# Value cache chunks: all 32 in the stage of keys and values, one behind each tile

## Chip, cores and metric

The kernel runs on one core of a Trainium2 chip. Its time is the time of one execution on the device in microseconds, the median of several; lower is better. A profiled execution of the same kernel gives its span (first to last instruction) and the record of every engine.

## What is computed

One block of a model, on 32 sequences of 32 tokens with 512 features (1024 tokens). Three parts follow each other:

1. a conditioned encoder and a bidirectional state-space block (at the start of the span);
2. attention with 32 query heads, 8 key heads and a paged cache, as below;
3. a feed-forward part with a top-8 memory.

```python
q = einsum('bsd,ed->bse', x, Wq); k = einsum(.., Wk); v = einsum(.., Wv)
q = rope(rmsnorm(q), pos); k = rope(rmsnorm(k), pos)
kc = k_cache[block_table]; vc = v_cache[block_table]     # 64 pages of 32 positions, 8 heads x 128
k_all = concatenate([kc, k]); v_all = concatenate([vc, v])
scores = where(valid, q @ k_all * SCALE, -1e30); probs = softmax(scores)
o = probs @ v_all;  out = o @ Wo
```

## The kernel before

Each fp32 product is made of three fp16 products: an operand is split into a high half (an fp16 cast) and a low half (the fp32 value minus the high half). So the value cache (64 pages, 2048 rows of 1024 numbers) has to be split once too, and written to a tensor in HBM, `vc16_s`, from which the attention loads its pages. This is cut into 32 chunks of 128 rows by 512 numbers (256 KB each). For chunk c:

- ScalarE does `cache_high(c)` (L927): it waits for the landing of the chunk and for the store of chunk c-3, casts the chunk (L930), issues the load of chunk c+3 (`cache_load`, L920) and the store of chunk c-1 (`cache_store`, L925).
- GpSimd does `cache_low(c)` (L650): it waits for the cast and subtracts (L652).

`cache_load(c+3)` waits until chunk c-1 is subtracted, as it reuses its landing buffer; `cache_store(c-1)` waits for the same. Both waits are ScalarE's own and hold up what stands behind them in its order. Landing buffers: 4 (`LAND`), split buffers: 3 (`OUT16`).

The work around it is tiled by 128 tokens by 512 columns. The stage of keys and values has 32 tiles, 16 of keys and 16 of values, in a written order: k0 k1 k2 v0 k3 v1 k4 ... v12 k15 v13 v14 v15 (`KV_ORDER`). Each engine walks over that order with its own program:

- TensorE: 12 matmuls for a tile into one of four PSUM banks (L1845); behind a key tile n the four transposes of key tile n-3 (L1859), which wait for GpSimd's scaled tile. A tile needs its bank read by the tile four back.
- ScalarE, key tile: squares (L901, L903), a square root for the tile before (L908), the cast of a turned key tile (L913). Value tile: the cast of the projected tile (L943), and behind eight of them (v2, v3, v6, v7, v10, v11, v14, v15) the high half of half a weight block (L816). Then the chunk.
- VectorE, key tile: the three products of `rotate` (L1414, L1417) into `ab`, which wait for the squares, a sum, a reciprocal, the low half of a turned tile (L1430). Value tile: its low half (L1435), and behind the same eight the low half of the weights (L1255).
- GpSimd, key tile: adds the two products (L665), scales the tile before (L659, `scale_key`). Then the chunk.
- The SP queue stores the split values and keys and loads the weights. ScalarE's first query tile waits for the first key store (`k_s<-stage`), as its squares are written over the stored buffer.

Then come four turns of 16 query tiles, where ScalarE and GpSimd have the same kind of work. In the first turn, each second tile has a chunk. Behind the first turn ScalarE issues the store of chunk 31, waits for all the stores and begins to load pages of the key cache, which take the same buffers.

The program of before has a chunk behind each value tile and each even key tile (24 in this stage) and behind each even query tile of the first turn (8).

Of the kernel before, what the change touches and what calls it, by code (L numbers as in the profile page):

```python
# [85 lines left out]
KTILES, VTILES, QTILES = 16, 16, 16  # L86
# [30 lines left out]
def encoder_attention_memory(nc, t):  # L117
    with ExitStack() as ctx:
# [232 lines left out]
        def after(eng, sem, value):  # L351

            if not isinstance(value, int) or value > 0:
                eng.wait_ge(sem, value)
# [249 lines left out]
        def _(pool):  # L604
# [45 lines left out]
            def cache_low(c):  # L650
                pool.wait_ge(s_vch, c + 1)
                pool.tensor_tensor(vcut[c % OUT16][:, 1, :], vland[c % LAND], vcut[c % OUT16][:, 0, :],  # L652
                                   ALU.subtract).then_inc(s_vcl, 1)

            def scale_key(n):
                pool.wait_ge(s_kr2, n + 1)
                pool.wait_ge(s_add, n + 1)
                x = heads(ab[:, n % 4, 0, :])
                pool.tensor_tensor(x, x, bc(kms[:, n, :], 2, [P, REP, D]), ALU.mult).then_inc(s_kn, 1)  # L659

            chunk = 0
            for kind, n in KV_ORDER:
                if kind == "k":
                    pool.wait_ge(s_ab, n + 1)
                    pool.tensor_tensor(ab[:, n % 4, 0, :], ab[:, n % 4, 0, :], ab[:, n % 4, 1, :], ALU.add).then_inc(s_add, 1)  # L665
                    if n >= 1:
                        scale_key(n - 1)
                elif n == 13:
                    scale_key(KTILES - 1)
                if kind == "v" or n % 2 == 0:  # L670
                    cache_low(chunk)
                    chunk += 1

            def page_row(b, n, count):
                return nc.values_load_multi_w_load_instructions(
# [3 lines left out]
            def copy_page(b, par, n, page=None):  # L679
                page = page_number(pool, b, n) if page is None else page  # L680
                pool.tensor_copy(kring[:, par, n, :], KT[:, ds(page * (HK * S), HK * S)]).then_inc(s_kc, 1)  # L681

            def pool_queries(i, pages=False):
                for n in range(QTILES):
                    pool.wait_ge(s_ab, KTILES + QTILES * i + n + 1)
                    pool.tensor_tensor(ab[:, n % 4, 0, :], ab[:, n % 4, 0, :], ab[:, n % 4, 1, :], ALU.add).then_inc(s_add, 1)  # L686
                    if pages:
                        pc = QTILES * (i - 1) + n
                        pool.wait_ge(s_kh, pc + 1)
                        pool.tensor_tensor(K16[:, ds(2 * pc, 2), 1, :], vo[:, n % 4, :].rearrange("p (a n) -> p a n", a=2),  # L690
                                           K16[:, ds(2 * pc, 2), 0, :], ALU.subtract).then_inc(s_kl, 1)
                    if isinstance(i, int) and i == 0 and n % 2 == 0:
                        cache_low(KTILES + VTILES // 2 + n // 2)
                    if isinstance(i, int) and i == QTURNS - 1:
                        if n == 0:

                            pool.wait_ge(s_kl, PAGES // 2 + 4)
                            pool.memset(vnew[:, :, :, :, :], 0.0).then_inc(s_vz, 1)
                        if n == QTILES - 6:
                            pool.wait_ge(s_pj, KTILES + VTILES + QTURNS * QTILES - 8)  # L700
                            pool.wait_ge(s_ids, 32)
                        if n >= QTILES - 6:
                            k = n - QTILES + 6
                            for c in range([0, 3, 6, 9, 12, 14][k], [3, 6, 9, 12, 14, 16][k]):
                                copy_page(0, 0, c)

            pool_queries(0)
            with pool.Fori(1, 3) as i:
                pool_queries(i, pages=True)
# [55 lines left out]
        def _(act):  # L765
# [139 lines left out]
            def key_rms(n):  # L905
                act.wait_ge(s_red, n + 1)
                act.wait_ge(s_sq, 3 * n + 3)
                act.activation(kms[:, n, :], kms[:, n, :], ACT.Sqrt, bias=eps_qk[:, :], scale=1.0 / D).then_inc(s_kr1, 1)  # L908
# [8 lines left out]
            def cache_load(c):  # L917
                after(act, s_vcl, c - LAND + 1)
                r, n = cache_rows(c)
                act.dma_start(vland[c % LAND], vrows[r, n]).then_inc(s_land[c % LAND], 16)  # L920

            def cache_store(c):
                act.wait_ge(s_vcl, c + 1)
                r, n = cache_rows(c)
                act.dma_start(vc16_s[r, :, n], vcut[c % OUT16]).then_inc(s_vout[c % OUT16], 16)  # L925

            def cache_high(c):  # L927
                act.wait_ge(s_land[c % LAND], 16 * (c // LAND) + 16)
                after(act, s_vout[c % OUT16], 16 * (c // OUT16))
                act.activation(vcut[c % OUT16][:, 0, :], vland[c % LAND], ACT.Copy).then_inc(s_vch, 1)  # L930
                if c + 3 < CHUNKS:
                    cache_load(c + 3)
                if c >= 1:
                    cache_store(c - 1)
# [10 lines left out]
            chunk = 0  # L945
            for kind, n in KV_ORDER:
                if kind == "k":
                    act.wait_ge(s_pj, K_AT[n] + 1)
                    if n >= 2:
                        act.wait_ge(s_red, n - 1)  # L950
                    squares(ksq[n % 2], K_AT[n], kms[:, n, :])
                    if n >= 1:
                        key_rms(n - 1)
                    if n >= 3:
                        key_high(n - 3)
                else:
                    value_high(n)
                    if n == 13:
                        key_rms(KTILES - 1)
                    if n >= 14:  # L960
                        key_high(n - 1)
                    if (kind, n) in SPLITS_AT:
                        w, h = SPLITS_AT[kind, n]
                        split_weights(w, (KV_SLOTS + (1, 2))[w], h)
                if kind == "v" or n % 2 == 0:
                    cache_high(chunk)
                    chunk += 1
            key_high(KTILES - 1)
            act.wait_ge(s_kst, 32)

# [19 lines left out]
            def act_queries(i, pages=False):  # L990
                if pages:
                    for n in range(3):
                        load_pages(QTILES * (i - 1) + n, n)
                for n in range(QTILES):
                    at = QTILES * i + n
                    act.wait_ge(s_pj, KTILES + VTILES + at + 1)
                    if at >= 2:
                        act.wait_ge(s_red, KTILES + at - 1)
                    squares(qsq[n % 2], n, qss[:, at, :])
                    if at == LASTQ + 1:  # L1000
                        query_norms(0, LASTQ)
                    if at >= 2:
                        query_high((at - 2) // QTILES, (at - 2) % QTILES)
                    slot = 4 + 2 * i + n // WTILES
                    if n % WTILES in (1, 2) and 5 < slot + 1 < len(WSLOTS):
                        split_weights(slot + 1, 1 + (slot + 1) % 2, n % WTILES - 1)
                    if pages:
                        pc = QTILES * (i - 1) + n
                        act.wait_ge(s_land[n % 4], 16 * CHUNKS // LAND + 64 * (i - 1) + 16 * (n // 4) + 16)
                        act.activation(K16[:, ds(2 * pc, 2), 0, :], vo[:, n % 4, :].rearrange("p (a n) -> p a n", a=2),  # L1010
                                       ACT.Copy).then_inc(s_kh, 1)
                        if n + 3 < QTILES:
                            load_pages(pc + 3, n + 3)
                    if isinstance(i, int) and i == 0 and n % 2 == 0:
                        cache_high(KTILES + VTILES // 2 + n // 2)

                    if isinstance(i, int) and i == QTURNS - 1 and n == WTILES + 1:
                        act.wait_ge(s_kst, 32)
                        act.wait_ge(s_qst[0], 16 * (HK - 1))
                        act.wait_ge(s_qst[1], 16 * (HK - 1))  # L1020
                        act.dma_start(kring16[:, 0, NPP].rearrange("p l n -> p (l n)"), k16_s[0]).then_inc(s_in[0], 16)
                        act.dma_start(q16[:, 0, 0:EARLY].rearrange("p g l n -> p g (l n)"), q16_s[0, :, 0:EARLY]).then_inc(s_in[0], 16)
# [1166 lines left out]
```

## Time and profile before

| | |
|---|---|
| median of 3 runs | 1217.68 us (1215.63 to 1218.72) |
| profiled execution | 1214.39 us |
| its span | 1212.6 us |
| its mean granted TensorE clock | 0.989 |
| TensorE, VectorE, ScalarE, GpSimd busy | 1176.1, 865.3, 735.4, 658.8 us |
| stage of keys and values in the span | about 170 to 266 us |
| first query turn | about 266 to 311 us |

The stretch from 170 to 311 us is where the change lies; the attention over the pages follows from 461 us on. PE is TensorE's matmuls, DVE VectorE, ACT ScalarE, POOL GpSimd; ACTq is ScalarE's sequencer where it issues a DMA. A granted clock of 1.00 is 2.4 GHz.

### The profile page before, as it was taken

Reading aid. Unit: us, or ns where it says so; the run is one execution under the profiler, and the core shown is the slowest. Engines: PE = TensorE matmul, PEld = TensorE weight load, DVE = VectorE, ACT = ScalarE, POOL = GpSimd, SP = SyncE. Lnnn points to the kernel's source line nnn. Section 1 sums busy time; section 2 is a strip of 40 time slices with the busy share of each in tenths; the row PEclk is TensorE's granted clock in tenths of the full one; section 3 lists DMA queues with packets and bytes.
Section 4 is the critical chain, followed back from the end, with each engine's and each line's share of the span. In section 5 each row is a group of like instructions: output and inputs, shape, how many; then the busy total and the mean of one; then the engine's idle time right before and its main releaser. Section 6 shows DMA issues by size and latency. Waiting matters only on the chain.

```text
span 1212.6 us, 32708 instructions
## 1 busy us (share of the span) xinstructions
PE 1176.1 (97%) x9575; PEld 766.9 (63%) x9575; DVE 865.3 (71%) x1910; ACT 735.4 (61%) x1701; POOL 658.8 (54%) x1093
## 2 busy tenths in 40 slices
PE   9999999999999997999999999999999989999998
PEld 3456654445555554888888888888888864444444
DVE  4587966768788887888888888888888865242327
ACT  2555546656677645777777777777777764231222
POOL 6300047766788755787777778777777720000020
PEclk9999899999999997999999999999999999999999
DMA  6100126697676538678877777777777779744001
GB/s 183 64 1 1 35 96 227 212 314 226 216 229 201 155 99 216 186 212 209 217 208 209 210 207 207 214 211 207 212 209 206 209 212 316 196 115 131 1 1 70
DMA packets 153310, 207.56 MB, mean 171 GB/s; under 512 B 16673, under 2 KB 107169, under 8 KB 152994
## 3 DMA queue, kind: packets, MB, share of 16 engines
q1 hardware_dynamic: 134706, 180.96, 53.2%
q10 hardware_dynamic: 18544, 25.86, 6.4%
q8 instruction: 30, 0.49, 0.2%
q14 instruction: 30, 0.25, 0.1%
HBM read 154.33 MB, written 52.43 MB: 171 GB/s over the span
## 4 chain that ended last, share of the span: by engine, by line
PE 79%; POOL 7%; DVE 6%; issue 3%; ACT 2%; DMA 1%; POOLq 1%; ACTq 0%; SPq 0%; DVEq 0%
PE psum L1935 14%; PE psum L1964 14%; PE psum L2015 14%; PE psum L1845 10%; PE psum L1949 10%; POOL KT L652 2%; PE psum L1967 2%; PE psum L1859 2%; PE psum L1947 2%; POOL ab L665 2%; PE psum L1681 1%; PE psum L1673 1%; POOL ab L659 1%; PE psum L1937 1%; DMA k_s<-stage 1%
## 5 line engine op out<-in xcount | busy, mean ns | idle before, releaser
L1515 DVE CUSTOM_DVE_ANT_0 prob<-psum,mask,nrow 128x544 f32<-128x544 f32 x256 | 199.5, 780 | 88.4 <-PE psum L1937 85.7
L1845 PE MATMUL psum<-w,x 128*128 128x512 f16 x1128 | 256.2, 379 | 1.0 <-issue 1.0
L716 POOL TENSOR_SCALAR prob<-prob,ri 128x544 f32<-128x544 f32 x256 | 185.0, 723 | 105.4 <-DVE ri L1522 95.8
L1051 ACT ACTIVATE phi<-psum 128x512 f16<-128x512 f32 (+1 forms) x256 | 166.2, 650 | 106.0 <-PE psum L1949 106.0
L1935 PE MATMUL psum<-kring,q 128*128 128x512 f16 x768 | 223.6, 382 | 5.3 <-DMA q<-q_s 2.4
L1964 PE MATMUL psum<-phi,vring 128*128 128x128 f16 x2048 | 206.7, 219 | 1.7 <-DVE plo L1528 1.7
L1528 DVE TENSOR_TENSOR plo<-psum,phi 128x512 f16<-128x512 f32 (+1 forms) x256 | 193.6, 757 | 13.1 <-ACT phi L1051 5.0
L1043 ACT ACTIVATE prob<-prob,mx 128x544 f32<-128x544 f32 x256 | 191.7, 749 | 11.6 <-DVE mx L1515 5.0
L681 POOL COPY kring<-KT 128x256 f32 x512 | 189.2, 401 | 14.1 <-issue 6.6
L1964 PE MATMUL psum<-plo,vring 128*128 128x128 f16 x1024 | 184.7, 219 | 0.0
L1845 PEld LDWEIGHTS psum<-w,x 128*128 128x128 f16 x1128 | 110.3, 98 | 117.0 <-issue 1.2
L2015 PE MATMUL psum<-wo,o 128*128 128x512 f16 x768 | 166.9, 379 | 2.7 <-DVE o L1571 2.7
L1964 PEld LDWEIGHTS psum<-phi,vring 128*128 128x128 f16 x2048 | 168.2, 98 | 1.9 <-ACT phi L1051 1.9
L1949 PE MATMUL psum<-pkb,prob 128*128 128x128 f32 x1024 | 158.8, 278 | 0.7 <-POOL prob L716 0.7
L1937 PE MATMUL psum<-kring,q 128*128 128x32 f16 x768 | 137.3, 179 | 0.0
L2015 PEld LDWEIGHTS psum<-wo,o 128*128 128x128 f16 x768 | 75.1, 98 | 91.9 <-issue 2.9
L1949 PEld LDWEIGHTS psum<-pkb,prob 128*128 128x128 f32 x1024 | 114.4, 142 | 16.3 <-POOL prob L716 1.5
L1935 PEld LDWEIGHTS psum<-kring,q 128*128 128x128 f16 x768 | 75.1, 98 | 69.7 <-issue 4.6
L686 POOL TENSOR_TENSOR ab<-ab 128x512 f32<-128x512 f32 x64 | 81.2, 1269 | 51.6 <-DVE ab L1417 50.3
L761 POOL TENSOR_TENSOR x2T<-x2T,hT 128x4096 f32<-128x4096 f32 x1 | 8.8, 8821 | 181.2 <-DVE hT L1583 181.2
L1964 PEld LDWEIGHTS psum<-plo,vring 128*128 128x128 f16 x1024 | 100.2, 98 | 1.4
L1414 DVE TENSOR_TENSOR ab<-psum,tabs 128x512 f32<-128x512 f32 x80 | 55.0, 688 | 55.0 <-ACT stage L903 31.5
(294 smaller groups left out, 1913.6 us busy)
## 6 DMA issues: line engine op xcount, KB each, us to landing
vring<-vc_s SPq DMA_DIRECT2D x512, 128.0 KB, 3.0
q_s<-stage SPq DMA_DIRECT2D x16, 1024.0 KB, 5.4
o_s<-oring SPq DMA_DIRECT2D x32, 512.0 KB, 2.6
q<-q_s SPq DMA_DIRECT2D x31, 512.0 KB, 3.2
oland<-o_s SPq DMA_DIRECT2D x8, 1792.0 KB, 11.8
KT<-in_vc ACTq DMA_DIRECT2D x32, 256.0 KB, 3.1
vc_s<-KT ACTq DMA_DIRECT2D x32, 256.0 KB, 3.7
wland<-in_wqT SPq DMA_DIRECT2D x8, 1024.0 KB, 5.5
```

The source lines that it names most:

```text
L681: pool.tensor_copy(kring[:, par, n, :], KT[:, ds(page * (HK * S), HK * S)]).then_inc(s_kc, 1)
L716: pool.tensor_scalar(prob[:, slot, :], prob[:, slot, :], ri[:, slot:slot + 1], PSCALE, ALU.mult, ALU.mult).then_inc(s_pn, 1)
L1043: act.activation(prob[:, slot, :], prob[:, slot, :], ACT.Exp, bias=mx[:, slot:slot + 1], scale=-1.0, accum_out=rs[:, slot:slot + 1]).then_ ...
L1051: act.activation(phi[:, half, LC * u:LC * u + LC + P * u], turned(u), ACT.Copy).then_inc(s_ph, 1)
L1515: dve.tensor_tensor_reduce(out=prob[:, slot, :], in0=score(k), in1=mask[:, k // 8 % 2, :], scale=nrow[:, k // 8 % 2, group(k):group(k) + 1 ...
L1528: dve.tensor_tensor(plo[:, half, at], turned(u), phi[:, half, at], ALU.subtract).then_inc(s_pl, 1)
L1845: mm = pe.matmul(out, lhsT=lhsT, rhs=rhs, start=(k == 0 and a + b == 0), stop=(k == KC - 1 and a == 1))
L1935: pe.matmul(s[:, 0:LC].rearrange("p (a c) -> p a c", c=S), lhsT=q, rhs=kring16[:, par, 0:NPP, l, S * g:S * g + S], start=m == 0, stop=m == 2)
L1937: mm = pe.matmul(s[:, LC:LK], lhsT=q, rhs=kring16[:, par, NPP, l, S * g:S * g + S], start=m == 0, stop=m == 2)
L1949: mm = pe.transpose(bank(4 + u)[:, P * c:P * c + P], prob[:, slot, P * c:P * c + P], G("ident"))
L1964: pe.matmul(o, lhsT=vring[:, par, c, l, D * g:D * g + D], rhs=part[:, half, at], start=(c == 0 and l == 0 and part is phi), stop=False)
L2015: mm = pe.matmul(bank(m), lhsT=o16[:, par, a, r, P * m:P * m + P], rhs=wo16[:, par, b, r, :], start=first and par + r + n == 0, stop=last ...
```

## The change

Every tile of the stage of keys and values gets a chunk, odd key tiles too, which makes 32; the first query turn has none. The work done for a chunk is the same, and so are its buffers and waits.

```diff
@@ gpsimd, stage of keys and values
-                if kind == "v" or n % 2 == 0:
-                    cache_low(chunk)
-                    chunk += 1
+                cache_low(chunk)
+                chunk += 1
@@ gpsimd, pool_queries
-                    if isinstance(i, int) and i == 0 and n % 2 == 0:
-                        cache_low(KTILES + VTILES // 2 + n // 2)
@@ scalar, stage of keys and values
-                if kind == "v" or n % 2 == 0:
-                    cache_high(chunk)
-                    chunk += 1
+                cache_high(chunk)
+                chunk += 1
@@ scalar, act_queries
-                    if isinstance(i, int) and i == 0 and n % 2 == 0:
-                        cache_high(KTILES + VTILES // 2 + n // 2)
```

## Rows read from the trace of the kernel before

**Rows 1.** The page, busy time of TensorE: us, share, instructions.

```profile
PE 1176.1 (97%) x9575; PEld 766.9 (63%) x9575; DVE 865.3 (71%) x1910; ACT 735.4 (61%) x1701; POOL 658.8 (54%) x1093
```

**Rows 2.** TensorE's timeline: start us, us, engine, line, operation; idle before.

```profile
208.69 5.34 PE L1845 MATMUL psum<-w,x 128*128 128x512 f16 x24
...
213.87 0.60 PE L1859 MATMUL psum<-pkb,ab 128*128 128x128 f32 x4
...
221.08 5.34 PE L1845 MATMUL psum<-w,x 128*128 128x512 f16 x24 [0.99 <-issue]
...
269.36 0.66 PE L1859 MATMUL psum<-pkb,ab 128*128 128x128 f32 x4 [2.85 <-POOL ab L686]
```

**Rows 3.** The chain of waits in the stage of keys and values.

```profile
213.09 3.22 POOL KT L652 x2
...
255.25 10.39 DMA k_s<-stage
```

**Rows 4.** ScalarE's timeline from key tile 8 to 10.

```profile
208.46 0.28 ACT L901 ACTIVATE vo<-psum 128x128 f32<-128x128 f32 x1 [1.47 <-PE psum L1845]
...
212.92 0.62 ACT L930 ACTIVATE KT<-KT 128x512 f16<-128x512 f32 x1
...
214.24 0.33 ACTq L920 DMA_DIRECT2D KT<-in_vc  x1
...
215.26 0.28 ACT L901 ACTIVATE vo<-psum 128x128 f32<-128x128 f32 x1 [1.72 <-issue]
...
219.69 0.28 ACT L901 ACTIVATE vo<-psum 128x128 f32<-128x128 f32 x1 [0.53 <-PE psum L1845]
```

**Rows 5.** GpSimd's timeline at key tile 8.

```profile
210.82 1.26 POOL L665 TENSOR_TENSOR ab<-ab 128x512 f32<-128x512 f32 x1 [0.78 <-DVE ab L1417]
...
213.04 3.26 POOL L652 TENSOR_TENSOR KT<-KT 128x512 f16<-128x512 f32 x2
```

**Rows 6.** VectorE's timeline: rotate of key tile 8, three weight splits.

```profile
196.59 1.93 DVE L1255 SCALAR_TENSOR_TENSOR w<-wland,w 128x1024 f16<-128x1024 f32 x1
...
210.00 0.75 DVE L1417 TENSOR_TENSOR ab<-psum,tabs 128x256 f32<-128x256 f32 x2
...
213.06 2.23 DVE L1255 SCALAR_TENSOR_TENSOR w<-wland,w 128x1024 f16<-128x1024 f32 x1 [0.25 <-ACT w L816]
...
257.05 1.23 DVE L1255 SCALAR_TENSOR_TENSOR w<-wland,w 128x1024 f16<-128x1024 f32 x1
```

**Rows 7.** GpSimd's timeline, the chunk beside the split of 196.59.

```profile
197.39 2.15 POOL L652 TENSOR_TENSOR KT<-KT 128x512 f16<-128x512 f32 x1
```

**Rows 8.** ScalarE's timeline, squares of key tiles 3, 5, 15, query tile 0.

```profile
182.39 0.28 ACT L901 ACTIVATE vo<-psum 128x128 f32<-128x128 f32 x1 [3.49 <-issue]
...
192.80 0.28 ACT L901 ACTIVATE vo<-psum 128x128 f32<-128x128 f32 x1 [1.59 <-issue]
...
250.37 0.28 ACT L901 ACTIVATE vo<-psum 128x128 f32<-128x128 f32 x1 [2.58 <-issue]
...
265.67 0.28 ACT L901 ACTIVATE stage<-psum 128x128 f32<-128x128 f32 x1 [3.14 <-DMA k_s<-stage]
```

**Rows 9.** Windows of 5 us: PE, PEld, DVE, ACT, POOL busy, clock, DMA share, GB/s.

```profile
260.00:265.00 5.00, 5.00 (x25) 2.24 (x23) 2.72 (x4) 2.03 (x3) 1.68 (x1) 1.00 1.05 342
```

**Rows 10.** Windows, TensorE's busy time and granted clock.

```profile
220.00:225.00 5.00, 4.01 (x20) 1.82 (x20) 3.73 (x8) 2.90 (x9) 4.68 (x4) 1.00 0.73 214
...
456.00:458.00 2.00, 0.66 (x4) 1.00 0.63 177
...
460.00:462.00 2.00, 2.00 (x10) 0.50 0.00 0
```

**Rows 11.** The chain of waits in the query turns.

```profile
303.31 2.60 PE psum L1845 x12
...
310.72 2.45 DMA vc_s<-KT
...
328.72 2.59 PE psum L1845 x12
```

## Prediction

> **What bounds the kernel now.** The page first: TensorE is busy for 97% of the span, so time is lost only where it comes to stand still [rows 1]. The change touches the stage of keys and values (170 to 266 us) and the first query turn behind it, so I read the chain of waits there, then each engine's own timeline. In TensorE's timeline a pair of tiles (one of values, one of keys) lasts 5.62 us: 24 matmuls from 208.69, four transposes from 213.87, 0.44 to the next pair at 214.31; one pair is held up by 0.99 us, and after the third query tile there is a hole of 2.85 us, until VectorE, then GpSimd have summed the first query tile [rows 2]. The chain shows why: the store of the key halves lands at 265.65, 10.39 us after its issue, and ScalarE's squares of the first query tile wait for it [rows 3].
>
> So TensorE sets this stage. But the chain runs over it in GpSimd's instructions: add, scale, cache_low, again and again [rows 3]. ScalarE's timeline has the reason, and it is the number on which everything rests. Call K(n) the time at which ScalarE starts its squares of key tile n. K(8) is 208.46 and K(9) is 215.26: 6.80 us apart, more than TensorE's 5.62. K(10) is 219.69: only 4.43 later [rows 4]. All pairs do this in turn. Key tile 8 is even and brings a chunk, tile 9 doesn't; two such pairs last 11.23 us, which is twice TensorE's 5.62. The pair with two chunks is too long for TensorE, the pair with one gives it back.
>
> **Why a pair with two chunks lasts 6.80 us.** It is a ring of waits across three engines [rows 4 to 6], read from K(8)=208.46. Squares end about 209.35. VectorE's three products of rotate follow, until 210.75. GpSimd adds from 210.82, then scales, and does cache_low of the key tile's chunk from 213.04 to 214.2. ScalarE meanwhile is in the value tile: its cast of the next chunk starts at 212.92, and then it must issue the load of chunk c+3. cache_load waits until chunk c-1 is subtracted, and c-1 is the key tile's chunk. Load at 214.24, then the store of chunk c-1, then the next squares at 215.26. No step of this ring is TensorE's. With no chunk on the key tile, c-1 is an older chunk, done before, and the ring is open. Six pairs of before have two chunks; three last 6.80 to 6.81 us and three (such as K(6), K(10), K(14)) 7.06 to 7.09, where VectorE came 0.3 us late from a weight split.
>
> **What the change does, part by part.**
>
> *It closes the ring in every pair.* Each key tile now has a chunk, so from K(3) to K(15) all 12 pairs have two. ScalarE's lag is no longer given back. What hides it: TensorE may be four tiles ahead (four banks). From the end of a key tile to the tile that needs its bank again are 8.65 us of its work (5.62 + 0.44 + 2.59), and the products end 2.3 us behind K, so 6.35 us of lag are free. They are soon used: before, ScalarE is already 1.4 us behind at K(9).
>
> *Pairs with a weight split get longer still.* Behind value tiles 2, 3, 6, 7, 10 and 11 both engines split half a weight block. In before, VectorE's part behind value tile 6 starts at 213.06 and GpSimd's cache_low at 213.04: GpSimd was first by 0.02 us. The opposite order is seen in the pair from K(5)=192.80, where VectorE's split (196.59) was issued during GpSimd's scale: it lasted 1.93 us instead of the 1.23 of the one at 257.05, with no GpSimd at its start, and cache_low behind it took 2.15 instead of 1.16, ending at 199.54, that is K(5)+6.74 [rows 6 to 8]. Once ScalarE is behind and the value tile is ready, it evacuates the value tile 2.1 us after K instead of 3.0 to 3.2, so VectorE has its split ready at about K+3.8, during scale: the pattern of K(5). Then cache_low of the key's chunk ends at K+6.74, and with 1.06 us of issue behind it (213.04+1.16 to 215.26) the pair lasts 7.8, long enough that the split no longer delays the next rotate: the other six pairs I take at 6.8. From below: GpSimd always wins, 6.8. I take 7.8, as the lagging order is that of the row at 196.59.
>
> The Trainium skill ("SBUF — State Buffer", on the shared port pair) says that VectorE with two SBUF inputs and GpSimd lock the pair for a whole instruction, and that whoever starts first keeps it. By that rule the six pairs cost 6 x 1.0 us if VectorE is first, nothing if GpSimd is. The rows above agree with it.
>
> *The beginning.* K(0) is as before. Key tile 1 now has a chunk, which stands in GpSimd's queue ahead of the add and the chunk of key tile 2, and ScalarE's load behind value tile 0 waits for just that chunk. One cache_low more, 1.16 us: K(3) comes 1.1 us later than its 182.39 [rows 8]. The wait at key tile 2 for chunk 1 lies ahead of it in the same queue and adds nothing.
>
> *The sum of the stage.* K(3) to K(15): 6 pairs x 6.8 + 6 pairs x 7.8 = 87.6 us. Before: 250.37 - 182.39 = 67.98 [rows 8]. K(15) is late by 1.1 + 87.6 - 68.0 = 20.7 us. The lag goes through in full: the free 6.35 us only let TensorE run ahead to the queries, where it must wait for the first summed query tile, three tiles on.
>
> *The end of the stage.* ScalarE's last work and the key store hang on K(15). Before, the squares of the first query tile came at 265.67 = K(15)+15.3, with the DMA engines full (share 1.05, 342 GB/s) [rows 9]. Now the last three tiles (chunks 29 to 31) load no chunk, where before each still loaded one. One to two loads of 0.25 MB are gone from under the key store: 0.5 MB / 342 GB/s = 1.5 us at most, 0.7 at least. I take 1.1. Late by 19.6.
>
> *TensorE's clock.* Before, the hole ahead of the first turned query is 2.85 us and the clock stays at full. Now TensorE is ahead and needs only the bank of value tile 14 for query tile 2; by the same durations that is free at K(15)+7.6, so it ends this tile at +10.2. It then waits for the squares (+14.2) and, as before, 3.7 us more (265.67 to 269.36), +17.9: a hole of 7 to 8 us. From 456 to 458 us TensorE was busy 0.66 of 2 us, and in 460 to 462 the granted clock was 0.50, 1.2 GHz [rows 10]. A few microseconds at half clock with full work behind the hole cost half their length: 0 if the clock doesn't fall, 2 from such a stretch of 4 us. I take 1, as the hole is longer than that of 2.85 us and about as empty as the stretch at 456. A second hole is at value tile 8, which needs the weight half that is split behind value tile 7; it costs nothing, as ScalarE's ring, not TensorE, is the bound there.
>
> *Removed from the first query turn.* Eight casts, eight subtracts and 16 DMA issues. The chain there is TensorE's, tile behind tile 3.03 us apart, until 305.9 [rows 11], so 0. At its end the chain is GpSimd's subtract of chunk 31, its store from 310.72 (2.45 us), and only then the page loads of turn 1. Now chunk 31 is long subtracted, but cache_store(31) still stands behind the turn: it is issued when ScalarE is through its last tile, about 310.3. Gain 0.4; the bound above is the 1.2 us that TensorE loses between 303.31 and 328.72 (25.41 us for eight tiles of 3.03).
>
> **Sum:** 20.7 - 1.1 + 1.0 - 0.4 = +20.2 us. The profiled execution took 1214.39 us (span 1212.6 and 1.8 around it), 3.3 under the median of 1217.68. The difference is carried over: 1237.9.
>
> **Rivals.**
> - *No collisions:* the ring closes but GpSimd keeps the port first, as at 213.04. All pairs 6.8: 20.2 - 6 = +14.2, 1232. For it: three of the three two-chunk pairs with a split went so before. Against: in them ScalarE waited for TensorE at the value tile, which it won't do any more. 0.20.
> - *A shorter ring:* the wait for chunk c-1 is partly met ahead, and the excess of a closed pair over TensorE's is half of 1.2 us. Without collisions, 14.2 - 12 x 0.6 = +7, 1225 (1221 to 1229). Nothing in the rows speaks for it. 0.10.
> - *More than the ring:* the store of a chunk must have landed before the cast three chunks on, which a full DMA queue can delay; and the clock: TensorE now idles 1.2 to 2.2 us in each pair. In 220 to 225 it was busy 4.01 of 5 us and the clock stayed full [rows 10]. If it does fall and the idle time vanishes in slow matmuls, or landings come late, some pairs get 1 to 2 us longer: 1243 to 1252. 0.11.
> - *Faster:* the ring's 1.2 us per pair is hidden if ScalarE's casts and issues can be done while TensorE is at work, because the removed query chunks were the real burden. This decides if a closed pair lasts at most 5.9 us. Then the hole of 2.85 us shrinks, as the key store lands earlier, the 1.2 us at the turn's end go too: up to -4, 1213.6. Against it stand six pairs of 6.8 and more. 0.03; the same with the hole left, 1216 to 1220: 0.04.
>
> **How the numbers follow.** The forecast, both ring and collisions: 0.52, alone 1234 to 1242. With 0.20 + 0.10 + 0.11 + 0.07 beside it. The range from 1227 to 1245 leaves out the hidden cases (0.07), most of the shorter ring (0.08) and the worse part of the longer (0.05): 2 in 10. A measurement of this kernel can tell 0.3%, 3.7 us. Faster 0.03, same 0.04, slower 0.93.
>
> **What would show it.** In the profile after: distances of the squares of key tiles all at 6.8 or 7.8, none at 4.4; behind value tiles 3, 7 and 11, and likely 2, 6 and 10, a cache_low of 2.15 us that holds the key's chunk; TensorE waiting 1.2 to 2.2 us in each pair from key tile 7 on; a hole of 7 to 8 us ahead of the first turned query; from there the same pace as before. Wrong would be the prediction if two-chunk pairs turn out below 6, or if the lag at K(15) doesn't reach the first turned query.

## The result, and the profile after

| | before | after |
|---|---|---|
| median (4 runs each) | 1216.76 us | 1235.54 us (1233.76 to 1237.99) |
| ratio, 95% interval | 1 | 1.0141 (1.0114 to 1.0169) |
| profiled execution | 1214.39 us | 1234.88 us |
| its span | 1212.6 us | 1233.1 us |

The change made the kernel slower, by 18.8 us in the medians and by 20.5 us in the two profiled executions. (The ratio on record, 1.0141, is lower than the plain quotient of the two medians, 1.0154; 1.41% of 1216.76 us is 17.2 us.) The forecast was 20.2 on the profiled one, 1237.9 for the median. Line numbers of the kernel after lie lower: L898 is L901 of before, L917 and L922 are L920 and L925, L927 is L930, L1249 is L1255.

ScalarE's timeline of the kernel after, the start of the squares of key tiles 3, 5, 8, 9, 10 and 15 and of query tile 0 (columns as in [rows 4]):

```profile
183.69 0.28 ACT L898 ACTIVATE vo<-psum 128x128 f32<-128x128 f32 x1 [2.50 <-PE psum L1839]
...
198.48 0.28 ACT L898 ACTIVATE vo<-psum 128x128 f32<-128x128 f32 x1 [3.78 <-issue]
...
219.88 0.28 ACT L898 ACTIVATE vo<-psum 128x128 f32<-128x128 f32 x1 [3.30 <-issue]
...
227.65 0.28 ACT L898 ACTIVATE vo<-psum 128x128 f32<-128x128 f32 x1 [3.74 <-issue]
...
235.45 0.28 ACT L898 ACTIVATE vo<-psum 128x128 f32<-128x128 f32 x1 [3.75 <-issue]
...
271.58 0.28 ACT L898 ACTIVATE vo<-psum 128x128 f32<-128x128 f32 x1 [0.42 <-issue]
...
285.58 0.28 ACT L898 ACTIVATE stage<-psum 128x128 f32<-128x128 f32 x1
```

No pair gives anything back: K(8) to K(9) is 7.77 us and K(9) to K(10) is 7.80, where before it was 6.80 and 4.43 [rows 4]. The twelve distances from K(3) to K(15) are 6.97, 7.82, 7.79, 6.79, 6.82, 7.77, 7.80, 6.80, 6.80, 7.79, 7.78 and 6.96. K(15) is 21.2 us later than before [rows 8]. Where ScalarE stood, the view has "issue": its sequencer is in the middle of issuing a load and a store, which had waited for GpSimd.

The ring itself, in the same timeline, from the cast of the value tile's chunk to the squares of key tile 9:

```profile
223.26 0.65 ACT L927 ACTIVATE KT<-KT 128x512 f16<-128x512 f32 x1
226.63 0.33 ACTq L917 DMA_DIRECT2D KT<-in_vc  x1
227.00 0.55 ACTq L922 DMA_DIRECT2D vc_s<-KT  x1
```

The cast begins 3.4 us before the load that stands behind it is issued. GpSimd's timeline says what the load waited for: scale, then the two subtracts, of which the first is the key tile's.

```profile
222.24 1.27 POOL L665 TENSOR_TENSOR ab<-ab 128x512 f32<-128x512 f32 x1 [2.31 <-DVE ab L1411]
223.47 1.04 POOL L659 TENSOR_TENSOR ab<-ab,kms 128x512 f32<-128x512 f32 x1
224.47 3.24 POOL L652 TENSOR_TENSOR KT<-KT 128x512 f16<-128x512 f32 x2
```

The load goes out at 226.63, just when the first subtract is done. 3.24 us for two subtracts is one of 1.16 and one that was held up by 1 us, by VectorE's part of the weight split, as the row of 197.39 was [rows 7]. VectorE's timeline has that split 0.8 us ahead of the subtract:

```profile
223.66 1.93 DVE L1249 SCALAR_TENSOR_TENSOR w<-wland,w 128x1024 f16<-128x1024 f32 x1
```

TensorE's timeline of the kernel after, its four largest stalls in the stage, and the first turned query:

```profile
208.70 4.07 PE L1839 MATMUL psum<-w,x 128*128 128x512 f16 x12 [2.09 <-DVE ab L1411]
...
233.46 7.21 PE L1839 MATMUL psum<-w,x 128*128 128x512 f16 x24 [8.04 <-issue]
...
269.30 0.66 PE L1853 MATMUL psum<-pkb,ab 128*128 128x128 f32 x4 [3.13 <-POOL ab L659]
...
276.26 1.12 PE L1853 MATMUL psum<-pkb,ab 128*128 128x128 f32 x4 [3.72 <-POOL ab L659]
277.17 4.97 PE L1839 MATMUL psum<-w,x 128*128 128x512 f16 x12
...
290.19 0.60 PE L1853 MATMUL psum<-pkb,ab 128*128 128x128 f32 x4
```

At 208.70 it waits for a bank. At 233.46 it has waited 8.04 us for the weights of value tile 8, whose second half is split behind value tile 7; from there to 266 us it has no wait at all. At 269.30 and 276.26 it waits for GpSimd's scaled key tiles 13 and 14. The last row is the first turned query, at 290.19: 20.8 us later than 269.36 of [rows 2], and with no idle time before it. From there the delay hardly changes: the span ends 20.5 us later.

The granted clock in the windows of the kernel after, TensorE's rows alone (busy time and count, clock, DMA share, GB/s):

```profile
206.00:208.00 2.00, 0.61 (x3) 1.00 0.96 362
208.00:210.00 2.00, 1.30 (x6) 0.99 0.94 252
210.00:212.00 2.00, 2.00 (x6) 0.50 1.06 384
...
226.00:230.00 4.00, 0.00 (x0) 1.00 0.46 140
230.00:234.00 4.00, 0.54 (x2) 0.56 0.55 189
234.00:238.00 4.00, 4.00 (x13) 0.59 0.83 251
238.00:242.00 4.00, 4.00 (x22) 1.00 1.00 332
...
274.00:278.00 4.00, 1.74 (x6) 0.60 0.76 247
278.00:282.00 4.00, 4.00 (x12) 0.54 1.04 342
```

It fell to its lower level, 1.2 GHz, three times: soon behind the wait that ends at 208.70, and already within the waits that end at 233.46 and 276.26. TensorE worked at that level for about 3, 4 and 5 us; value tile 15 took 4.97 us instead of 2.75. The first two fell into a stretch where ScalarE's ring, not TensorE, was the bound: the pairs there last 7.8 and 6.8 us as elsewhere.

### The profile page after: what moved, and what is told of

Same layout as the page of the kernel before. It is cut to its first block, busy times and chain, and to the rows that moved or that the text cites. A ratio compares the mean times of both kernels' runs of the same rounds, so it can differ in the third digit from the quotient of the medians.

```text
span 1233.1 us, 32708 instructions
## 1 busy us (share of the span) xinstructions
PE 1184.6 (96%) x9575; PEld 770.1 (62%) x9575; DVE 865.4 (70%) x1910; ACT 735.4 (60%) x1701; POOL 657.2 (53%) x1093
## 4 chain that ended last, share of the span: by engine, by line
PE 80%; POOL 6%; DVE 5%; issue 4%; DMA 2%; ACT 2%; SPq 1%; POOLq 1%; ACTq 0%; DVEq 0%
PE psum L1958 13%; PE psum L2009 13%; PE psum L1929 13%; PE psum L1839 13%; PE psum L1943 9%; POOL KT L652 2%; PE psum L1961 2%; PE psum L1853 2%; PE psum L1941 2%; DMA vc_s<-KT 2%; POOL ab L665 1%; PE psum L1675 1%; PE psum L1667 1%; POOL ab L659 1%; PE psum L1931 1%
## 5 line engine op out<-in xcount | busy, mean ns | idle before, releaser
L1839 PE MATMUL psum<-w,x 128*128 128x512 f16 x1128 | 262.1, 385 | 11.2 <-issue 8.0
L680 POOL COPY kring<-KT 128x256 f32 x512 | 189.2, 402 | 14.2 <-issue 6.6
```

What stands on the lines that cost most here:

```text
L1839: mm = pe.matmul(out, lhsT=lhsT, rhs=rhs, start=(k == 0 and a + b == 0), stop=(k == KC - 1 and a == 1))
```

## The experiments

Nine kernels were run, in three groups (1 to 3 and 5; 4, 6, 8 and 9; 7), each group with its own runs of the kernel before on the same chip. The ratios are to those; the medians of the kernel before were 1217.38, 1216.79 and 1218.70 us, so differences of 2 us between groups say nothing.

| kernel | median | ratio, 95% interval |
|---|---|---|
| GpSimd's subtract ahead of the add | 1215.84 | 0.9982 (0.9952 to 1.0013) |
| ring opened by buffers and a later store | 1217.01 | 0.9988 (0.9963 to 1.0013) |
| more landing buffers only | 1229.02 | 1.0111 (1.0067 to 1.0155) |
| later store only | 1236.90 | 1.0155 (1.0119 to 1.0191) |
| small weight splits | 1232.27 | 1.0121 (1.0080 to 1.0162) |
| half of the odd key tiles | 1229.24 | 1.0092 (1.0062 to 1.0122) |
| after, squares apart | 1235.52 | 1.0140 (1.0102 to 1.0178) |
| open ring, early last store | 1214.66 | 0.9976 (0.9949 to 1.0003) |
| the same, squares apart | 1212.56 | 0.9968 (0.9949 to 0.9987) |

The theory is a ring of waits from ScalarE over VectorE and GpSimd back to ScalarE. The rival is plainer: 32 chunks in one stage are more work than ScalarE has time for there.

**1. One order on GpSimd.** In the kernel after, a key tile's chunk is subtracted ahead of that tile's add, not behind its scale.

```diff
             for kind, n in KV_ORDER:
+                if kind == "k":
+                    cache_low(chunk)
+                    chunk += 1
                 if kind == "k":
                     pool.wait_ge(s_ab, n + 1)
...
-                cache_low(chunk)
-                chunk += 1
+                if kind == "v":
+                    cache_low(chunk)
+                    chunk += 1
```

> The changed kernel with one order altered: on GpSimd, a key tile's chunk is subtracted ahead of the add and scale of that tile, not behind them. Buffers, waits, ScalarE's program and all work are those of the changed kernel. Theory (a ring of waits): the load behind the value tile then waits for a subtract that is done by K+3.3 instead of K+5.8, the ring is open, key tiles' squares are 5.6 us apart and the time falls to 1213 to 1218 us, a ratio to the kernel before of 0.997 to 1.001. Rival (ScalarE's amount of work, 32 casts and 64 DMA issues in one stage, is the bound): nothing changes, 1234 to 1238 us.

Measured 1215.84 us, ratio 0.9982 (0.9952 to 1.0013). ScalarE's program is to the letter that of the kernel after, so its amount of work is not the cause. In ScalarE's timeline of this kernel the squares of key tiles 8 and 9 start at

```profile
216.58 0.28 ACT L902 ACTIVATE vo<-psum 128x128 f32<-128x128 f32 x1 [0.42 <-issue]
...
221.75 0.27 ACT L902 ACTIVATE vo<-psum 128x128 f32<-128x128 f32 x1
```

5.2 us apart, and those of key tile 7 at 210.47: the two pairs together last 11.28 us, TensorE's pace. Single pairs still differ (that from K(10) lasts 6.81 us, the ones behind it 5.93 and 5.30), but K(3) to K(15) takes 68.3 us in all, where it was 68.0 before and 87.9 after.

**2. The ring opened on ScalarE's side.** GpSimd's order is left; there are more buffers, and the store goes one chunk later (that of chunk 30 then stands behind the first query turn, with that of chunk 31).

```diff
-LAND, OUT16 = 4, 3
+LAND, OUT16 = 8, 4
...
-                if c >= 1:
-                    cache_store(c - 1)
+                if c >= 2:
+                    cache_store(c - 2)
```

> The changed kernel with 8 landing buffers and 4 split buffers, and with the store of chunk c-2 instead of c-1 behind the cast of chunk c; GpSimd's order is that of the changed kernel. Theory (a ring of waits): neither load nor store waits for the key tile's own subtract, so the pairs fall to TensorE's 5.6 us and the time to 1213 to 1218 us. Rival (amount of work on ScalarE): 1234 to 1238 us, as the work is the same. Rival (contention among DMA transfers): also unchanged.

Measured 1217.01 us, 0.9988 (0.9963 to 1.0013). Same work, same bytes, other waits: the loss is gone here too. The squares of key tiles 8, 9 and 10 start at 208.81, 214.43 and 220.04, 5.62 and 5.61 us apart, and TensorE doesn't stand anywhere in the stage. Only the hole ahead of the first turned query is left, 3.70 us:

```profile
269.22 1.12 PE L1854 MATMUL psum<-pkb,ab 128*128 128x128 f32 x4 [3.70 <-POOL ab L685]
```

**3 and 4. Which of the two waits?** The load and the store each wait for the same subtract. Each was relieved alone: first the landing buffers (`LAND` 8, `OUT16` 3), then the store (`LAND` 4, `OUT16` 4, `cache_store(c - 2)`).

> The changed kernel with 8 landing buffers instead of 4 and nothing else. The load of chunk c+3 no longer waits for the subtract of chunk c-1, but the store of chunk c-1 right behind it does. Theory (either wait closes the ring): 1233 to 1237 us, pairs of key tiles still 6.8 and 7.8 us, at most 0.3 us a pair shorter as the load's issue goes ahead. Rival (the landing buffers are what is short): 1214 to 1220 us.

> The changed kernel with the store put off by one chunk (c-2 behind the cast of chunk c, 4 split buffers), while the landing buffers stay 4 and the load of chunk c+3 still waits for the subtract of chunk c-1. Theory (either wait closes the ring, and load and store are both issued behind the one wait that is left): the pairs stay at 6.8 and 7.8 us, 1233 to 1238 us. Rival (the store's wait is the one that closes it): 1214 to 1220 us.

Buffers alone: 1229.02 us, 1.0111 (1.0067 to 1.0155). Store alone: 1236.90 us, 1.0155 (1.0119 to 1.0191). Neither opens the ring. The first was expected at 1233 to 1237 and came 4 us below that. In part I had the price of the load's issue too low, and the range was narrower than its own 0.3 us a pair allows. Its ScalarE timeline, key tiles 5 and 6:

```profile
197.71 0.55 ACTq L922 DMA_DIRECT2D vc_s<-KT  x1
198.36 0.28 ACT L898 ACTIVATE vo<-psum 128x128 f32<-128x128 f32 x1 [3.37 <-POOL KT L652]
...
205.13 0.55 ACTq L922 DMA_DIRECT2D vc_s<-KT  x1
205.78 0.28 ACT L898 ACTIVATE vo<-psum 128x128 f32<-128x128 f32 x1 [3.37 <-POOL KT L652]
```

That pair lasts 7.42 us, those without a split 6.42: each 0.37 us less than in the kernel after, which fits the load's issue (0.33 us and the gap behind it) gone out of the ring. Twelve pairs make 4.5 us, and the two profiled spans differ by 4.6. The medians differ by 6.5 us; where the other 2 us come from isn't shown (the runs of this kernel scatter from 1227.62 to 1240.38). Relieving the store alone gave nothing, as both issues then still stand behind the load's wait.

**5. The port.** In the kernel after, VectorE's part of four of the eight half blocks' splits (behind value tiles 6, 7, 10, 11) was cut to 16 columns of 512; the low halves of the other columns are not computed.

```diff
+                cols = slice(0, 16) if isinstance(n, int) and n in (3, 4) else slice(0, WCOLS)
-                dve.scalar_tensor_tensor(out=w16[:, par, 1, 2 * h:2 * h + 2], ...
+                dve.scalar_tensor_tensor(out=w16[:, par, 1, 2 * h:2 * h + 2, cols], ...
```

> The changed kernel with VectorE's part of the weight splits of two of the blocks (behind value tiles 6, 7, 10 and 11) cut from 512 to 16 columns; the low halves of the other columns stay as they were, so the computation is changed there. Theory (the port is locked): in four of the six long pairs GpSimd's subtract is no longer held up, they fall from 7.8 to 6.8 us, and the squares of key tile 15 come 4 us earlier: 1230 to 1233 us. Rival (the 7.8 us come from the waits or from ScalarE's own half of the split, not from the port): the pairs stay at 7.8 and the time at 1234 to 1238 us.

Measured 1232.27 us, 1.0121 (1.0080 to 1.0162), 3.3 us below the kernel after in the medians. The pair from K(9) lasts 6.81 us (226.65 to 233.46) instead of 7.80; that from K(5), whose split is whole, still 7.78. K(15) is at 267.50, 4.1 us earlier than in the kernel after. GpSimd's timeline at key tile 9:

```profile
230.24 1.04 POOL L659 TENSOR_TENSOR ab<-ab,kms 128x512 f32<-128x512 f32 x1
231.23 2.27 POOL L652 TENSOR_TENSOR KT<-KT 128x512 f16<-128x512 f32 x2
```

Two subtracts in 2.27 us where they took 3.25, though they wait for nothing that VectorE's split makes. So about 1 us of each long pair comes from VectorE's split, and ScalarE's own half of it, which is untouched here, costs nothing.

**6. Half of the change.** The kernel before, with a chunk behind the odd key tiles 1, 3, 5 and 7 too: the condition in both programs becomes

```diff
-                if kind == "v" or n % 2 == 0:
+                if kind == "v" or n % 2 == 0 or n < 8:
```

> The kernel before with a chunk also behind the odd key tiles 1, 3, 5 and 7 (28 chunks in the stage), the other four behind each fourth query tile. Theory: up to key tile 8 all is as in the changed kernel, 11.4 us late, and TensorE stands before value tile 8, whose weights are split behind value tile 7. From there pairs with one chunk again give ScalarE's lag back, but TensorE can't make up what it lost, apart from the hole of 2.85 us: plus 8 to 12 us, 1225 to 1229 us. Rival (the lag is fully given back by the later pairs and hidden by TensorE's free banks): 1217 to 1221 us.

Measured 1229.24 us, 1.0092 (1.0062 to 1.0122), at the upper edge of what was expected. The lag is not given back. Behind K(9) a pair of 3.39 us shows ScalarE catching up, but TensorE had already stood 8.05 us ahead of value tile 8 (234.55, before 221.08: 13.5 us late). ScalarE then waits for TensorE (a pair of 9.61 us), and the last pairs are as before (6.80, 4.43, 7.07). The hole at the first query stayed (2.89 us), since K(15) at 265.66 is 15.3 us late and the squares of the first query tile wait for the key store again, until 281.01. Half of the added chunks make two thirds of the loss, 0.92 of 1.41%.

**7. Is the key store on the path after?** In the kernel after, the squares of the first query turn were written to columns that nothing uses in that turn, so that they need not wait for the key store; that wait now stands behind the first turn.

```diff
+        qsq0 = [KT[:, KEEP0 + WCOLS * n:KEEP0 + WCOLS * n + WCOLS] for n in range(2)]
...
             key_high(KTILES - 1)
-            act.wait_ge(s_kst, 32)
...
-                    squares(qsq[n % 2], n, qss[:, at, :])
+                    squares((qsq0 if isinstance(i, int) and i == 0 else qsq)[n % 2], n, qss[:, at, :])
...
+            act.wait_ge(s_kst, 32)
             for i in range(1, 3):
                 act_queries(i, pages=True)
...
```

> The changed kernel, with the squares of the first query turn written to columns that nothing uses then, so that they don't wait for the first key store; ring and all else as in the changed kernel. Theory read from the trace of the changed kernel: there TensorE stood before the transposes of key tiles 13 and 15, which wait for GpSimd's scaled tiles, not ahead of the first turned query, so the key store is off the path: 1233 to 1237 us, at most 1 us below the changed kernel. Rival (the prediction's own step: the squares that wait for the key store set the first turned query): 1229 to 1233 us.

Measured 1235.52 us, 1.0140 (1.0102 to 1.0178), as the kernel after (1.0141). TensorE's timeline has the same two waits as after, ahead of the transposes of key tiles 13 and 14 (the expectation has 15 for the second, wrongly: value tile 14 is followed by the transposes of key tile 14):

```profile
270.74 0.66 PE L1855 MATMUL psum<-pkb,ab 128*128 128x128 f32 x4 [3.44 <-POOL ab L661]
...
277.65 0.66 PE L1855 MATMUL psum<-pkb,ab 128*128 128x128 f32 x4 [3.66 <-POOL ab L661]
278.14 2.75 PE L1841 MATMUL psum<-w,x 128*128 128x512 f16 x12
...
290.60 0.66 PE L1855 MATMUL psum<-pkb,ab 128*128 128x128 f32 x4 [1.50 <-POOL ab L687]
```

One thing differs: the granted clock stayed at 1.00 here, and value tile 15 took 2.75 us instead of 4.97. The first query is turned at 290.60, which is K(15)+17.6 (K(15) is 272.98 here), after a wait of 1.50 us for its sum. The squares of the first query tile, free of the key store, start at K(15)+13.9; in the kernel after it was K(15)+14.0.

**8 and 9. A version that beats both.** All 32 chunks stay in the stage, with the ring open on both sides (experiments 1 and 2 together), and the last two stores are issued at query tiles 1 and 2. The second kernel has the squares apart as well. The first text below is for the first kernel; its "same kernel" is the one that the second text describes.

> The same kernel, but with the squares of the first query turn where they were, so that they wait for the key store. Theory: the hole of 3 to 4 us ahead of the first turned query stays, only the end of the first turn gains: 1213 to 1217 us, ratio 0.997 to 1.000.

> All 32 chunks in the stage of keys and values with the ring open (8 landing and 4 split buffers, store of chunk c-2, GpSimd's subtract of a key tile's chunk ahead of its add), the last two stores issued at query tiles 1 and 2, and the squares of the first query turn written to columns that nothing uses then, so that ScalarE's first query tile no longer waits for the key store. Theory: the hole ahead of the first turned query (2.85 us before, 3.70 us in the open-ring kernel) goes, and with it the 1.2 us lost at the end of the first turn: 1210 to 1214 us, ratio 0.994 to 0.998. Rival (the hole is then made by the next wait, for the second key store ahead of the first turned query's cast): 1215 to 1218 us.

Measured 1214.66 us, 0.9976 (0.9949 to 1.0003), and 1212.56 us, 0.9968 (0.9949 to 0.9987). The time of the first is as expected, its hole isn't: 0.56 us ahead of the first turned query instead of 3 to 4, and 1.83 us ahead of the transposes of a key tile, 12 us earlier. The second beats the kernel before by 0.3%, clear of noise by little; the first by itself can't be told from it, nor can the two from each other. In the second kernel's TensorE timeline two stalls are left between 168 and 345 us, 0.71 and 0.81 us:

```profile
220.75 5.34 PE L1846 MATMUL psum<-w,x 128*128 128x512 f16 x24 [0.71 <-issue]
...
255.42 0.66 PE L1860 MATMUL psum<-pkb,ab 128*128 128x128 f32 x4 [0.81 <-POOL ab L661]
```

The holes of 2.85 us and of 0.33 and 0.43 us at the end of the first turn are gone; the span is 1207.7 us, 4.9 below that of before.

## Why the prediction held, and which of its steps didn't

*The ring closes in every pair.* Right, and shown: no distance of 4.4 us is left, and two ways of opening the ring, which leave the work as it is, take the loss away.

*Pairs at 6.8 and 7.8 us.* Right: six pairs from 7.77 to 7.82, and four from 6.79 to 6.82. Two others, 6.97 and 6.96, were 0.16 us longer. Of K(14)'s pair the trace says why: ScalarE's cast waited for the store of the chunk three before and began at 270.53, 0.17 us after GpSimd's subtract of the key tile's chunk (269.20, 1.16 us) was done.

```profile
270.53 0.63 ACT L927 ACTIVATE KT<-KT 128x512 f16<-128x512 f32 x1 [3.34 <-DMA vc_s<-KT]
```

It is the "more than the ring" rival, in one pair and of 0.16 us, where 1 to 2 were allowed for. K(3)'s pair has no such wait; there GpSimd's add comes 2.53 us behind K instead of 2.36, and why is left open.

*The port.* Right, by experiment 5: four splits cut, 4.1 us less at K(15). In the lagging order VectorE's split is there first in all six pairs, by 0.8 us, as in the row of 196.59, and the subtract of the key tile's chunk takes 2.13 to 2.15 us in each.

*The beginning.* 1.3 us late at K(3), forecast 1.1.

*K(15).* Forecast 20.7 us late, measured 21.2.

*TensorE's waits in the stage.* Forecast 1.2 to 2.2 us in each pair from key tile 7 on. That is not what came: beside 0.44 us at 222.22 there was one wait, the 8.04 us ahead of value tile 8, and TensorE then ran without a wait until the transposes of key tile 13. The forecast knew of that hole and rightly gave it no price, as K(9) to K(15) went on at the ring's pace.

*The end of the stage.* Forecast: squares of query tile 0 at K(15)+14.2, behind the key store. Measured 14.0, but not behind it. The key stores landed 4.8 to 9.2 us after their issue (before: 5.9 to 11.7), and in the kernel after nothing waited for them there. ScalarE came to these squares straight from its work for value tile 15, which it got late (it stood 1.64 us, until 282.18, for the slow projection) and whose chunk had to wait for a store. Where the clock stayed full (experiment 7), the wait for that store was 1.95 us, and the squares came at K(15)+13.9 all the same. That the number fits is luck.

*The hole and the clock.* This step was wrong. It let TensorE run through the last tiles up to query tile 2, by K(15)+10.2, and then stand for 7 to 8 us until the first query was summed. What I left out is that TensorE's own order has the transposes of key tiles 13 to 15 between the last value tiles, and these wait for GpSimd's scaled tiles. It stood there, 3.13 and 3.72 us ahead of those of 13 and 14, reached query tile 0 only at 282.4 and turned the first query at K(15)+18.6, without a wait. Experiment 7 shows that the key store no longer matters. The forecast had +17.9 and 1 us of clock, 18.9 in all: the sum came out within 0.3 us though its path was another one, which is luck. The clock's share was of the right size: value tile 15 took 2.2 us more, but in the profile of experiment 7, where it took none, the first query was turned at K(15)+17.6, only 1.0 us earlier.

*The first query turn.* Forecast 0.4 us gained. Between the first turned query and the end of the span 0.3 us were gained.

*The sum.* +20.2 forecast, +20.5 in the profiled executions, +18.8 in the medians, whose 95% interval (1.14 to 1.69%) is 14 to 21 us.

## What to carry to other kernels

An engine that issues DMAs waits in its own program order: a wait for another engine's last step, placed behind a cast, ties two in-order programs to a ring whose length no busy share shows. Measure the ring by the distance between two starts of the same instruction on the engine that waits; if only every second one is longer than the bound, the kernel lives on the ones between, and filling them up costs the whole excess. The cure cost nothing that could be measured here: let the engine in the middle do the awaited work first, or wait for a step that is one round older, on every wait of the ring at once.

## What the runs showed of the hardware

- A subtract on GpSimd that meets VectorE's split of a weight half block (both inputs in SBUF) is held up: 2.13 to 2.15 us instead of 1.16, in each of six pairs; with the split cut to 16 columns a subtract took 1.15 again. The split itself, which comes during GpSimd's scale, took 1.93 us instead of 1.23. The Trainium skill, "SBUF — State Buffer", on the shared port pair, says that the one that starts first keeps it for its whole instruction; these rows agree.
- TensorE's granted clock stayed at its upper level through a stall of 3.13 us and (before) one of 2.85 us, and fell to 1.2 GHz in the one of 8.04 us, and in one of 3.72 us that came 3.2 us behind that of 3.13. One and the same stall does not always do it. Behind 2.09 us at the same place of the stage the next tile took 4.07 us in the kernel after and 2.75 us in the kernel with the later store only. Behind 3.44 and 3.66 us at the end of the stage (experiment 7) the clock stayed at 1.00. Behind 2.89 us ahead of the first turned query (experiment 6) the next tile took 4.44 us, where behind the 2.85 us of before the clock stayed full.
- The issue of a load costs ScalarE's order 0.37 us (0.33 us and the gap behind it), and where it stands in a ring this is paid in full: with the load's issue ahead of the wait, each of twelve pairs was 0.37 us shorter. A store's issue took 0.55 us, 0.65 us to the squares behind it; no run took it out of the ring alone.
